# Ternary weights made inside layer 1's attention, another order of work in the feed-forwards, and a result stored in pieces

**Profile.** One profiled execution on the slowest core, in us unless ns is written; L12 is line 12 of the kernel. 1 busy time (PEld: TensorE's weight loads), 2 busy tenths in 40 slices (PEclk: granted clock), 3 DMA queues, 4 the chain that ended last, 5 costly groups with the idle time before them and its releaser, 6 DMA issues. The chain is left out here.

```text
span 4021.8 us, 54881 instructions
## 1 busy us (share of the span) xinstructions
PE 3639.0 (90%) x19935; PEld 2561.0 (64%) x20020; DVE 2523.1 (63%) x4927; ACT 1982.9 (49%) x4132; POOL 774.8 (19%) x844
## 2 busy tenths in 40 slices
PE   6999999999388997876999999969899999999989
PEld 5878788877265996641333333248777777777767
DVE  5656666655663664637888888725566666666643
ACT  3555555555342332414777777723355555555532
POOL 1000000000031442320000000030244444444410
PEclk9999999999698997977999999989999999999999
DMA  1000000000100000001000000010000000000000
GB/s 51 11 7 11 11 5 11 11 5 2 53 1 2 1 0 21 1 18 48 19 22 16 17 17 17 1 77 1 22 11 7 11 5 11 11 7 9 2 32 22
DMA packets 33057, 61.42 MB, mean 15 GB/s; under 512 B 7442, under 2 KB 21650, under 8 KB 30970
## 3 DMA queue, kind: packets, MB, share of 16 engines
q1 hardware_dynamic: 32810, 58.12, 4.6%
HBM read 48.53 MB, written 9.18 MB: 14 GB/s over the span
## 5 line engine op out<-in xcount | busy, mean ns | idle before, releaser
L1595 DVE TENSOR_REDUCE ga5m_nm<-ga5m_M 128x1 f32<-128x1024 f32 x512 | 605.9, 1220 | 128.5 <-PE ga5m_M L1498 126.6
L1583 ACT ACTIVATE ga5m_pr<-ga5m_E 128x512 f32<-128x512 f32 x1024 | 558.5, 600 | 233.7 <-PE ga5m_E L1534 216.9
L376 PE MATMUL at_A<-at_pT,at_V 128*128 128x512 f32 (+3 forms) x1536 | 519.2, 488 | 7.4 <-issue 5.0
L319 POOL TENSOR_TENSOR at_prob<-at_prob,at_slope_row 128x128 f32<-128x128 f32 (+7 forms) x256 | 369.6, 1447 | 576.6 <-DVE at_prob L570 576.4
L376 PEld LDWEIGHTS at_A<-at_pT,at_V 128*128 128x128 f32 x1536 | 283.9, 190 | 248.7 <-issue 204.3
L464 ACT ACTIVATE at_pT<-at_T 128x512 f32<-128x512 f32 (+3 forms) x768 | 347.2, 488 | 107.1 <-PE at_T L417 105.8
L1498 PE MATMUL ga5m_M<-ga5m_K,ga5m_Q 128*128 128x512 bf16 x978 | 304.3, 390 | 62.5 <-DMA ga5m_Q<-in_zrows 40.5
L417 PE MATMUL at_T<-all_ident,at_prob 128*128 128x128 f32 x2304 | 336.4, 273 | 9.0 <-ACT at_pT L464 9.0
L1534 PE MATMUL ga5m_E<-ga5m_Q,ga5m_K 128*128 128x512 bf16 x986 | 336.0, 382 | 4.1 <-ACT ga5m_pr L1583 2.6
L1534 PEld LDWEIGHTS ga5m_E<-ga5m_Q,ga5m_K 128*128 128x128 bf16 x1024 | 98.9, 97 | 302.8 <-ACT ga5m_pr L1583 221.4
L417 PEld LDWEIGHTS at_T<-all_ident,at_prob 128*128 128x128 f32 x2304 | 268.2, 140 | 31.6 <-issue 8.9
(11 more groups left out here) (300 smaller groups left out, 8550.9 us busy)
## 6 DMA issues: line engine op xcount, KB each, us to landing
ga5m_Q<-ga_qs SPq DMA_DIRECT2D x96, 96.0 KB
at_raw_qk<-in_pqk SPq DMA_DIRECT2D x32, 256.0 KB, 2.8
at_raw_v<-in_pv SPq DMA_DIRECT2D x16, 256.0 KB, 3.0
at_raw_o<-in_po SPq DMA_DIRECT2D x32, 128.0 KB, 2.1
ga_qs<-ga5s_part SPq DMA_DIRECT2D x6, 512.0 KB
ga5m_K<-ga_ks SPq DMA_DIRECT2D x48, 48.0 KB
all_X<-in_x SPq DMA_DIRECT2D x1, 2048.0 KB
tq_raw<-in_gu SPq DMA_DIRECT2D x1, 2048.0 KB, 8.1
```

The source lines that it names most:

```text
L319: nc.gpsimd.tensor_tensor(dst[:, 0:end], dst[:, 0:end], slope_row[n // 2 % 2][:, 0:end], ALU.add).then_inc(ramp_done, 1)
L376: mm = nc.tensor.matmul(bank[:, lo:GQ * P], V[b][:, kt, col:col + DH], pT[g][:, kt, lo:GQ * P], start=(kt == 0), stop=(kt == GQ * (g + 1) ...
L1583: nc.scalar.activation(pr[e % NR][:, :], Eb[e % 3][:, :], ACT.Exp, scale=scale).then_inc(e_done, 1)
L1595: nc.vector.tensor_reduce(nm[half % 2][:, m:m + 1], Mb[v % 2][:, :], AX.X, ALU.max, negate=True).then_inc(m_free[v % 2], 1)
```

**Starting point.**

- time, median of 3 runs: 4014.04 us (4010.78 to 4014.31)
- the profiled execution, its own time: 4023.62 us
- its span: 4021.8 us
- TensorE busy (matmuls): 3639.0 us, 90%
- VectorE busy: 2523.1 us, 63%
- ScalarE busy: 1982.9 us, 49%
- GpSimd busy: 774.8 us, 19%
- mean granted TensorE clock: 0.956

**Computes.**

```python
def ternary_quant(w_fp32, g=64):
    w = w_fp32.astype(jnp.bfloat16)
    w_g = w.reshape(-1, g)
    scale = jnp.clip(jnp.mean(jnp.abs(w_g), axis=-1, keepdims=True), 1e-08, None)
    q = jnp.clip(jnp.round(w_g / scale), -1, 1)
    w_hat = (q * scale).reshape(w.shape)
    return w + jax.lax.stop_gradient(w_hat - w)
...
    wq_gu = ternary_quant(w_gate_up)                       # 2048 x 256
    gate, up = jnp.split(jnp.einsum('bsd,hd->bsh', x, wq_gu), 2, axis=-1)
    hn = rms_norm(_silu(gate) * up)
    return jnp.einsum('bsh,dh->bsd', hn, ternary_quant(w_proj))   # 256 x 1024
```

**Patch.** The separate ternary blocks are gone. Their 12 pieces are loaded, cast, averaged (a `mean` use of a bank A), compared with the scale and rounded inside layer 1's attention, at steps named by CAST, MEAN and ROUND; the last five operations of a piece are GpSimd's, the three that read the mean and the scale VectorE's. The ternary weights' tiles now live from layer 1 on, so the v bias is loaded in pairs of heads. In `normed_swiglu` (all four), VectorE's measuring and normalising, GpSimd's roots and the transposes have other places. ff8 stores the result in 8 pieces, each after its own addition.

```diff
@@ causal_attention
+            pieces = [(w_dram[:, x:x + NCOL], tile.rearrange("p c n -> p (c n)")[:, x:x + NCOL])
+                      for w_dram, tile in ternary for x in range(0, w_dram.shape[1], NCOL)]
+            CAST = [(4 * (i // 2) + 2) * QT + (3, 6)[i % 2] for i in range(len(pieces))]
+            MEAN = [(4 * (i // 2) + 2) * QT + (4, 7)[i % 2] for i in range(len(pieces))]
+            ROUND = [(4 * (i // 2) + 2) * QT + (7, 9)[i % 2] for i in range(len(pieces))]
...
+            at += [(t % QT, "mean", n, i) for i, t in enumerate(MEAN) if t // QT == n]
...
+                if ternary and h % 2 == 1:
+                    for i in range(h - 1, min(h + 1, len(pieces))):
+                        if i >= 2:
+                            sp.wait_ge(cast_done, i - 1)
+                        sp.dma_start(raw_t[i % 2][:, :], pieces[i][0]).then_inc(t_in[i % 2], 16)
...
+            def round_piece(i):
+                x, out = wb[i % 2][:, :], pieces[i][1]
...
+                pool.wait_ge(cut_done, 2 * i + 2)
+                nc.gpsimd.tensor_tensor(up[:, :], up[:, :], dn[:, :], ALU.subtract).then_inc(tern_step, 1)
...
+                nc.gpsimd.tensor_tensor(dn[:, :], up[:, :], sc[i % 2][:, :], ALU.mult).then_inc(tern_step, 1)
...
+                nc.gpsimd.tensor_tensor(up[:, :], dn[:, :], x, ALU.subtract).then_inc(tern_step, 1)
...
+                nc.gpsimd.tensor_tensor(dn[:, :], x, up[:, :], ALU.add).then_inc(tern_step, 1)
...
+                nc.gpsimd.tensor_copy(out, dn[:, :]).then_inc(tern_step, 1)
...
+                elif what == "mean":
+                    pe.wait_ge(mag_done, which + 1)
+                    mm = nc.tensor.matmul(bank[:, :], consts["group"][:, :], mag[:, :], start=True, stop=True)
...
+            def cast_piece(i):
...
+                nc.scalar.activation(wb[i % 2][:, :], raw_t[i % 2][:, :], ACT.Copy).then_inc(cast_done, 1)
...
+                nc.scalar.activation(mag[:, :], wb[i % 2][:, :], ACT.Abs).then_inc(mag_done, 1)
...
+                elif what == "mean":
...
+                    nc.vector.tensor_scalar(scale_of, bank[:, :], 1e-8, None, ALU.max).then_inc(free, 1)
+                    dve.wait_ge(free, i // 2 + 1)
+                    nc.vector.scalar_tensor_tensor(ups[which % 2][:, :], scale_of, 257.0 / 512.0, x,
+                                                   ALU.mult, ALU.is_lt).then_inc(cut_done, 1)
+                    nc.vector.scalar_tensor_tensor(dns[which % 2][:, :], scale_of, -257.0 / 512.0, x,
+                                                   ALU.mult, ALU.is_gt).then_inc(cut_done, 1)
@@ normed_swiglu
+        if save is not None:
+            @block.sync
+            def _(sp):
+                for i in range(2 * NG):
+                    sp.wait_ge(y_out, i + 1)
+                    sp.dma_start(save[0][:, 2 * i:2 * i + 2, :], X[:, 2 * i:2 * i + 2, :]).then_inc(save[1], 16)
+                sp.wait_ge(save[1], 16 * 2 * NG)
@@ TensorE
             def turn_next(g):
...
-                    pe.wait_ge(ms_done, g + 1)
+                    pe.wait_ge(ms_done, min(g + 2, NG))
...
             def square_sums(g):
...
-                if nxt is not None and g:
-                    pe.wait_ge(next_done, g * DC)
+                if nxt is not None and g >= 2:
+                    pe.wait_ge(next_done, (g - 1) * DC)
...
                     gate_up(g, f)
-                    if nxt is not None and f == 0 and g >= 2:
-                        turn_next(g - 2)
                     if f == 1 and g:
+                        down(g - 1, 0)
                         if rms:
                             square_sums(g - 1)
-                        down(g - 1, 0)
                     if f == 2 and g:
                         down(g - 1, 1)
-                    if f == 5 and g + 1 < NG:
+                    if nxt is not None and f == 2 and g >= 2:
+                        turn_next(g - 2)
+                    if f == 4 and g + 1 < NG:
                         turn(g + 1)
-            if nxt is not None:
-                turn_next(NG - 2)
             down(NG - 1, 0)
             if rms:
                 square_sums(NG - 1)
+            if nxt is not None:
+                turn_next(NG - 2)
             down(NG - 1, 1)
@@ ScalarE
-                if nxt is not None and f == 1 and g >= 2:
+                if nxt is not None and f == 3 and g >= 2:
                     copy_next(g - 2)
@@ GpSimd
+                if rms and f == 2 and g:
+                    inverse(g - 1)
+                if nxt is not None and f == 5 and g:
+                    next_root(g - 1)
                 if rms:
                     gather(F)
-                    if f == 1 and g:
-                        inverse(g - 1)
-                if nxt is not None and f == 5 and g:
-                    next_root(g - 1)
@@ VectorE
                 if F:
                     low(F - 1)
-                if nxt is not None and len(nxt) == 2 and f == 1 and g >= 2:
-                    next_low(g - 2)
-                if f == 1 and g and rms:
-                    mean_square(g - 1)
-                if f in (2, 3) and g:
-                    add(g - 1, f - 2)
-                if g + 1 < NG:
-                    if f in (0, 1):
-                        measure(g + 1, range(2 * f, 2 * f + 2))
-                    if f == 1:
+                if f == 1:
+                    if g + 1 < NG:
+                        measure(g + 1, range(GT))
                         shifted(g + 1)
-                    if f in (2, 3):
-                        normalise(g + 1, range(2 * f - 4, 2 * f - 2))
-                    if f == 6:
-                        low_turned(g + 1)
-                if nxt is not None and g:
-                    if f in (4, 5):
-                        next_measure(g - 1, range(2 * f - 8, 2 * f - 6))
-                    if f == 5:
+                    if nxt is not None and g >= 2:
+                        next_normalise(g - 2, range(GT))
+                if f == 2:
+                    if g and rms:
+                        mean_square(g - 1)
+                    if g + 1 < NG:
+                        normalise(g + 1, range(GT))
+                    if g:
+                        add(g - 1, 0)
+                        if nxt is not None:
+                            next_measure(g - 1, range(2))
+                if f == 3 and g:
+                    add(g - 1, 1)
+                if f == 4 and nxt is not None:
+                    if g >= 2 and len(nxt) == 2:
+                        next_low(g - 2)
+                    if g:
+                        next_measure(g - 1, range(2, GT))
                         next_shifted(g - 1)
-                    if f in (6, 7):
-                        next_normalise(g - 1, range(2 * f - 12, 2 * f - 10))
+                if f in (6, 7) and g + 1 < NG:
+                    low_turned(g + 1, f - 6)
             low(NF - 1)
-            if nxt is not None and len(nxt) == 2:
-                next_low(NG - 2)
+            if nxt is not None:
+                next_normalise(NG - 2, range(GT))
             if rms:
                 mean_square(NG - 1)
             add(NG - 1, 0)
             if nxt is not None:
+                if len(nxt) == 2:
+                    next_low(NG - 2)
                 next_measure(NG - 1, range(2))
```

More of the change, by code:

```diff
@@ L152, in _, with causal_attention @@
                 mm.then_inc(turn_done, 1)
-def causal_attention(nc, name, X, XT, consts, packs, scale, tri, alibi_dram=None, out_bias=None):
+def causal_attention(nc, name, X, XT, consts, packs, scale, tri, alibi_dram=None, out_bias=None, ternary=()):
     alibi = alibi_dram is not None
@@ L185, in causal_attention @@
         else:
-            bv = s.sb("bv", [P, HEADS * DH])
+            bv = [s.sb(f"bv{i}", [P, PAIR]) for i in range(2)]
             bo = s.sb("bo", [P, D])
+        if ternary:
+            NCOL = 512
+            pieces = [(w_dram[:, x:x + NCOL], tile.rearrange("p c n -> p (c n)")[:, x:x + NCOL])
+                      for w_dram, tile in ternary for x in range(0, w_dram.shape[1], NCOL)]
+            raw_t = [s.sb(f"raw_t{i}", [P, NCOL]) for i in range(2)]
+            wb = [s.sb(f"wb{i}", [P, NCOL], BF16) for i in range(2)]
+            mag = s.sb("mag", [P, NCOL], BF16)
+            sc = [s.sb(f"sc{i}", [P, NCOL], BF16) for i in range(2)]
+            ups = [s.sb(f"up{i}", [P, NCOL], BF16) for i in range(2)]
+            dns = [s.sb(f"dn{i}", [P, NCOL], BF16) for i in range(2)]
+            t_in = [s.sem(f"t_in{i}") for i in range(2)]
+            cast_done, mag_done, cut_done, tern_step = s.sem("cast"), s.sem("mag"), s.sem("cut"), s.sem("tern_step")
+            CAST = [(4 * (i // 2) + 2) * QT + (3, 6)[i % 2] for i in range(len(pieces))]
+            MEAN = [(4 * (i // 2) + 2) * QT + (4, 7)[i % 2] for i in range(len(pieces))]
+            ROUND = [(4 * (i // 2) + 2) * QT + (7, 9)[i % 2] for i in range(len(pieces))]
+        else:
+            CAST = MEAN = ROUND = []
```

(128 more changed lines are left out.)

**Forecast.** TensorE bounds layer 1's attention, a chain over three engines the ternary stage, and TensorE waiting for VectorE the RMS feed-forwards. 64 - 7 + 30 + 4 = 91 us, so 3923 us from 4014, range 3897 to 3950.

**Effect.** Run time went down by 1.1%.

The changed kernel took 3969.4 us, median of 4 runs (3960.83 to 3975.23), against 4013.77 us before, median of 4 runs too (4010.78 to 4014.31): a ratio of 0.9885, 95% interval 0.9864 to 0.9905. That is 44 us faster, about half of the 91 us forecast and above the range (3897 to 3950 us).

The account below looks back on a forecast made before the run.

Parts of the forecast that it names:

- The stage taken away: Ternary stage behind layer 1's attention: its 65.00 us go, less about 1 us for the next block's start, so 64 us.
- The work moved into the attention: Layer 1's attention: averaging matmuls, VectorE operations mostly in its slack, and delayed row maxima cost 7 us.
- delayed row maxima: Layer 1's attention: row maxima delayed by the added VectorE operations may cost TensorE some 3 us more.
- The forecast's own way to the other side: Layer 1's attention: each of twelve pieces stalls the score pipeline over 8 us, giving about 4020 us; slower had chance 0.02.
- GpSimd's 60 operations are free: Layer 1's attention: the ternary pieces' 60 operations on GpSimd add no time.
- The new order of the feed-forwards: ff2 and ff4: tiles and splits ready earlier remove about half of 50 us TensorE idle, 26 us, plus 4 of clock.
- the normalised tiles of the next layer: ff2: TensorE idles 7.1 us for these; with them ready earlier, about half of all idle time should go.
- the waits for the splits: ff2: TensorE idles 4.4 us for the transposed input's split; ready earlier, about half of all idle time should go.
- The store in pieces: End of the kernel: only the last 256 KB piece is left behind the end, saving 4 us.

**Why the prediction was wrong.**

The direction was right and the size was not: 44 us measured where 91 were forecast. Two terms were mis-sized, and each turned out to be one detail of order on VectorE.

**The stage taken away: right.** The separate ternary stage, 64 us of almost idle TensorE, went as a whole.

**The work moved into the attention, forecast at 7 us: it cost 23.** The attention went from 976 to 999 us. The forecast set 25 us of VectorE against 387 us of its idle time over the whole stage, and named delayed row maxima (3 us) as what TensorE might wait for. But VectorE's operations run in the order of its program, and the three operations of a piece stood ahead of the output additions that free one of TensorE's two PSUM banks, with one row maximum between them. Each pair of pieces held TensorE at that bank for 0.8 us and then for 1.9 us; in all a pair cost 3.2 us, and 4.8 us in the two pairs where the clock fell behind the wait. With the comparisons moved to a point where VectorE is idle, while TensorE multiplies probabilities by V (and GpSimd's rounding moved in its program, which alone changed nothing), the attention took 976.5 us again and the kernel 3939.8 us, 30 us less. So the averaging matmuls and the additional use of the banks cost at most 0.5 us. The forecast's own way to the other side, a stall of over 8 us for each piece, was the right kind of loss, at a fifth to a third of that size.

The step "GpSimd's 60 operations are free" failed with it. GpSimd's rounding of a pair's first piece ran beside VectorE's comparisons of the second, which went from 0.69 to 0.92 and 1.64 us (and one of GpSimd's from 1.16 to 1.48). With one wait that kept the two apart they took 0.69 us, and a pair cost 2.0 us in place of 3.2: 7 of the 23 us. This is what the Trainium skill says (SBUF — State Buffer, "Who interferes with whom"): a VectorE instruction with two SBUF inputs contends with a GpSimd instruction that reads SBUF. The trace agrees: these comparisons have both inputs in SBUF, while the scale operation, whose input is in PSUM, took 0.68 us beside the same GpSimd work. The contention costs only where the bottleneck waits for it: with the comparisons moved, one of them still took up to 1.64 us, and the attention lost nothing.

**The new order of the feed-forwards, forecast at 30 us: nothing.** With the ternary part alone the kernel took 3970.8 us, against 3969.4 with everything. The forecast counted the idle time of the two RMS layers (ff2 and ff4) and let half of it go; it did not follow where each operation had gone, nor did it look at ff6 and ff8, whose code is the same. One of the two splits of the next group's input (XT's low part) had moved from slice 6 to slice 7, behind the activation of the group's last slice, and TensorE's first matmul of the next group needs it. So in ff6 and ff8 it waited up to 2.6 us at a group's start where it had waited at most 0.4, and they lost 12 us and 5 (8 without the store's gain). In ff2 the normalised tiles of the next layer came earlier, as forecast (TensorE's wait for them fell from 11.9 to 4.8 us), but the waits for the splits, which the forecast had going down, rose from 8.8 to 12.0 us; the forecast had counted 4.4 of these 8.8, the row of one of the two parts. With both splits at slice 6, and all else as in the change, the kernel took 3936.5 us, 33 us less, and ff2's waits for the splits were 7.6 us.

So this one line had hidden all that the rest of the order is worth: with the splits at slice 6, ff2 and ff4 together took 29 and 31 us less in two executions than with the old order and the same ternary work. That this equals the 30 us forecast is in part luck, since half of the idle time was a guess.

**The store in pieces, forecast at 4 us: 3.3.** From the start of the last addition to the end it was 7.6 to 7.7 us with one transfer (two traces) and 4.3 to 4.4 with eight (three traces); the last piece lands in 2.0 us where the whole took 6.3. No run changed the store alone.

**The clock** made the loss in the attention larger. One wait of 1.84 us was followed by matmuls of 0.63 us in place of 0.39 for about 3 us; there were two such falls, and this attention was 3.6 us longer than two others without any (995.4 and 995.5 us), whose waits were the same. The clock goes with the spread of the times, too: the changed kernel's four runs lie 14 us apart, the fastest with a mean granted clock of 0.971 and the two slowest with 0.964. In ff2 the profiled changed kernel was lucky: 145.4 us at a clock of 0.89, where three other executions of the same code, with the same waits to 0.1 us, took 151.8 to 152.4 at 0.85 to 0.86.

**The main cause**, then, of gaining half of what was forecast: two pieces of VectorE work in the wrong place in its queue, ahead of something that TensorE waits for, 30 us in the attention and 33 us in the feed-forwards. With both put right the kernel took 3914.3 us; the sum of the forecast, 3923, was near what the change could give and not what it gave. What stays open is how the 33 us divide: the shorter waits for the splits are 20.5 us of them, and the rest, in the clock or elsewhere, was not separated.

**What to carry to other kernels.**

Idle time summed over a stage says little of what one more operation costs: ask what stands behind it in that engine's queue, and whether the bottleneck waits for it (here a piece's 2 us of VectorE held TensorE for 0.7 to 0.8 us ahead of an addition that frees a bank, for 1.9 us where GpSimd stretched them to 3.2, and not at all in the next half of the attention). When work is spread more evenly over steps, look at the last step before a boundary: an operation moved there waits for that step's whole chain. And moving an operation in the program of an engine that waits for nothing there need not move it in time: GpSimd's rounding, placed four steps later in its program, did not begin later, and one wait did move it. One profiled execution also says less of a stage than it seems: the same ff2 code with the same waits took 145.4 us in one and about 152 in three others.

**What the runs showed of the hardware.**

VectorE and GpSimd slowed one another in these places only where VectorE read both inputs from SBUF: 0.69 us became 0.92 and 1.64, while GpSimd's operations went from 1.16 to 1.48 and from 0.61 to 0.95. VectorE operations that read PSUM at the same time kept their durations (0.68 us for the scale, 0.47 to 0.49 for each output addition). GpSimd's rows in the changed kernel (start, duration), beside which VectorE's scale operation began at 133.69 us (0.68 us long) and its two comparisons at 134.41 (0.92) and 135.26 (1.64):

```profile
133.62 1.16 POOL L366 TENSOR_TENSOR at_up<-at_dn,at_wb 128x512 bf16<-128x512 bf16 x1
134.87 1.48 POOL L368 TENSOR_TENSOR at_dn<-at_wb,at_up 128x512 bf16<-128x512 bf16 x1
136.41 0.95 POOL L370 CAST tern_w<-at_dn 128x512 fp32r<-128x512 bf16 x1
```

They look like two engines taking turns: each slowed operation began while one of the other engine ran, and was longer by what was left of that one less about 0.14 us. The comparison that began at 135.26 had 1.09 us of GpSimd's operation before it and lost 0.95; the one at 134.41 had 0.37 and lost 0.23; GpSimd's at 134.87 had 0.46 and lost 0.32. This is worked out from the rows; no run tested it by itself.

TensorE's granted clock went to its lower level (1.2 of 2.4 GHz; 0.51 from 139.24 to 142.18 us) after a single wait of 1.84 us within dense work. The changed kernel's stretches around it; TensorE had been idle from about 136.8 to 138.67 us:

```profile
134.00:137.00 3.00, 2.84 (x25) 2.60 (x23) 2.96 (x4) 1.95 (x4) 2.86 (x3) 1.00 0.37 138
137.00:138.50 1.50, 0.00 (x0) 0.00 (x0) 1.40 (x6) 0.76 (x3) 1.42 (x2) 1.00 0.00 0
138.50:141.90 3.40, 3.23 (x9) 2.56 (x10) 1.72 (x7) 1.36 (x3) 3.17 (x4) 0.61 0.02 5
141.90:145.00 3.10, 3.10 (x12) 2.10 (x11) 1.67 (x3) 1.31 (x4) 1.03 (x2) 0.87 0.00 0
```

The same wait in four other pairs of pieces left the clock at full speed. In the four profiled executions with this attention code there are 24 such waits of 1.83 to 1.89 us; three were followed by a mean clock of 0.59 to 0.72 over the next few microseconds, in different pairs, and 21 by 1.00. So such a fall comes in some executions only, and the length of the wait does not tell which. None followed the six waits of 0.66 to 0.68 us in their place once the two engines were kept apart.
